# Delta mixer: the unit diagonal of the triangular inverse written by GpSimd ahead of time, its first level by one masked copy on DVE

## The chip, the cores and the metric

The kernel runs on one core of one Trainium2 chip, as a single program. The metric is the time of one execution on the device in microseconds (us). Three runs of the kernel before gave 3978.43 us as their median (3974.97 to 3980.59).

## What is computed

Four layers are added onto a residual stream `x` of 2 x 1024 rows of 512 values: a decay mixer, a gated feed-forward block with 2:4 sparsity, the delta mixer, and the feed-forward block again. The change touches the delta mixer alone, which is this part of the reference:

```python
def step(S, xs):
    qt, kt, vt, gt, bt = xs
    S = S * jnp.exp(gt)[..., None, None]
    kv = jnp.einsum('bhk,bhkv->bhv', kt, S)
    delta = (vt - kv) * bt[..., None]
    S = S + jnp.einsum('bhk,bhv->bhkv', kt, delta)
    o = jnp.einsum('bhk,bhkv->bhv', qt * scale, S)
    return (S, o)
```

The kernel doesn't walk this token by token. It cuts the tokens into chunks of 128 and solves the dependence of the deltas within one chunk as a triangular system. For that it needs the inverse of a unit lower triangular 128 x 128 matrix for each chunk and value head. It builds the (transposed) inverse `Tt` by doubling: with the diagonal and the first off-diagonal entries of 2 x 2 blocks in place, six more levels join blocks of 2, 4, 8, 16, 32 and 64 rows.

## The kernel before, in words

The function `delta_mixer` walks eight key heads. Under each key head, eight chunks (two batches side by side) are worked off in four pairs, so there are 32 pairs. One pair holds two flights, A (the even chunk) and B (the odd one), with buffers of their own. A flight handles four systems at once (`U = 4`: 2 batches x 2 value heads), so `f.At` and `f.Tt` are 128 x 512. Each engine has an instruction list of its own, written by hand, and they meet only at semaphores. An engine works its list strictly in order, so a wait holds up all that stands behind it.

In a pair, for each flight f:

- PE makes decays, transposes keys and values (`tokens`, L1759 and L1762), multiplies keys with queries (`products`, L1769), and DVE builds `f.Pt` (`within_chunk`, L1527) and then, in `matrices`, the system `f.At` in four steps (L1537).
- Before the change, `matrices` goes on with two DVE operations over 128 x 512: L1541 multiplies `At` by the mask `joins[:, 0]` into `Tt`, and L1544 adds the identity. `joins[:, 0]` is nonzero only at the entries that join row pairs, that is at every second column of `Tt`.
- Then come the levels. In level i, PE transposes `Tt` (`turn_back`, L1781), ACT copies that to `f.T` (L1281, L1283), PE multiplies (`level_x`, L1792), ACT copies (L1292), PE multiplies (`level_y`, L1806), and DVE puts the new blocks into `Tt` with a masked copy (`level`, L1555; mask `new_part`, source in PSUM, in runs of 2 elements at i = 0, then 4, 8, 16 and 32; the last level is a plain copy, L1552).
- At the end, `solve` (L1824) multiplies with `Tt` and raises `pd`. It is the last reader of `Tt` in that chunk. DVE then makes `d_end` (L1569), PE updates the state and makes the output, DVE gates it (L1585, L1589), ACT squares it (L1314), DVE scales (L1593, L1595), GpSimd raises to the power -0.5 (`rsqrt_of_output`, L1153), DVE applies it (L1599, L1602).

The two flights are interleaved. The part of PE's list around the change is, in this order: `tokens(A)`, the first half of the next chunk's q and k projection for A (L1734), `project_out` of the last B (L1854), `products(A)`, `decays(B)`, `tokens(B)`, the second half of that projection (L1734, 8 matmuls), **`turn_back(A, 0)`**, `products(B)`, `level_x(A, 0)`, a projection piece, `level_y(A, 0)`, a piece, `turn_back(A, 1)`, a piece, `level_x(A, 1)`, a piece, **`turn_back(B, 0)`**. `products(B)` also waits for the four squares of B's keys and queries on ACT (L1264). DVE's list there is: `add_up(B)` of the last pair (L1610, waits for `project_out`), `within_chunk(A)`, `matrices(A)`, factors and scales of B (L1497 to L1520), `level(A, 0)`, `within_chunk(B)`, `matrices(B)`, `level(A, 1)`, `level(B, 0)`.

GpSimd's list of a pair is `masked_decay(A)` (L1141), `rsqrt_of_keys(A)` (L1148), the same for B, `chunk_of_x` for B and for A (L1130), `rsqrt_of_output(A)`, `rsqrt_of_output(B)` (L1153).

The semaphore `T` counts the steps of `Tt`, `TN` per chunk: 8 before (two of `matrices`, six levels).

## Time and profile before

| what | value |
|---|---|
| median of three runs | 3978.43 us (3974.97 to 3980.59) |
| the profiled execution: time, span | 3979.25 us, 3977.5 us |
| PE matmul busy, share of the span | 3679.3 us, 93% |
| PE weight load busy | 2912.3 us, 73% |
| DVE busy | 2155.0 us, 54% |
| ACT busy | 1703.8 us, 43% |
| GpSimd busy | 500.7 us, 13% |

How to read it: the weight load of a matmul (PEld) overlaps the matmul before it, so the two rows are not added. PE is busy nearly all of the span, so a stretch of the program gets shorter only where PE stands still in it. The busy shares of DVE, ACT and GpSimd say only that they have room on average. The delta mixer's 32 pairs lie between about 1030 and 3350 us of the span. An ordinary pair takes 69 us. Idle time in a row stands in brackets, with the engine and line that ended it; "issue" is a gap for which the profile shows no releaser.

### The profile page before, as it was taken

The numbers are of one execution on the slowest core, as the hardware profiler recorded it, in microseconds if no ns is written. First come the engines' busy times: TensorE is split into PE (matmuls) and PEld (weight loads), VectorE is DVE, ScalarE is ACT, GpSimd is POOL, SyncE is SP. The second block draws the span as 40 slices with busy tenths as digits, with TensorE's granted clock in tenths as the row PEclk, the third lists the DMA queues.
The fourth block names the chain that finished last, engine by engine and source line by source line (L and its number), as shares of the span: only waits on it lengthen the run. The fifth ranks groups of instructions, "written<-read, shape, count | busy, mean of one in ns | idle before, by whom it ended". The sixth has DMA issues, their size and how long they took to land. (4 is left out here: it accounts for less than half of the span.)

```text
span 3977.5 us, 57381 instructions
## 1 busy us (share of the span) xinstructions
PE 3679.3 (93%) x19830; PEld 2912.3 (73%) x19830; DVE 2155.0 (54%) x4759; ACT 1703.8 (43%) x4092; POOL 500.7 (13%) x342
## 2 busy tenths in 40 slices
PE   5997999996899999999999999999999997799998
PEld 2434787883778778788788787787787885687787
DVE  6773555553564554554655645645545554455454
ACT  3342223221554554555555545545545543322321
POOL 1123003000011111111110111101101100301200
PEclk8998999998999999999999999999999999899999
DMA  4003103012000000000000000000000000212110
GB/s 155 22 21 117 43 32 126 33 36 89 17 1 0 23 1 1 23 1 1 23 1 1 23 1 1 23 1 1 23 1 1 17 11 27 102 42 85 64 53 32
DMA packets 56731, 126.25 MB, mean 32 GB/s; under 512 B 2864, under 2 KB 4016, under 8 KB 55472
## 3 DMA queue, kind: packets, MB, share of 16 engines
q1 hardware_dynamic: 56496, 123.26, 8.7%
q8 instruction: 130, 2.13, 0.2%
q14 instruction: 105, 0.86, 0.1%
HBM read 98.09 MB, written 25.17 MB: 31 GB/s over the span
## 5 line engine op out<-in xcount | busy, mean ns | idle before, releaser
L1734 PE MATMUL banks<-b_x_cur,b_w_cur 128*128 128x256 f32 x2048 | 526.4, 386 | 7.9 <-ACT b_w_cur L1196 7.1
L1555 DVE COPY_PREDICATED b_Tt<-b_new_part,banks 128x256 f32<-128x256 uint8 x320 | 157.8, 493 | 672.6 <-PE banks L1806 672.6
L895 PE MATMUL banks<-f_x_hi,f_w_hi 128*128 128x512 f32 x1024 | 408.5, 399 | 38.8 <-ACT f_silu L764 20.3
L895 PE MATMUL banks<-f_x_lo,f_w_hi 128*128 128x512 f32 x1024 | 406.6, 397 | 0.0
L895 PE MATMUL banks<-f_x_hi,f_w_lo 128*128 128x512 f32 x1024 | 406.4, 397 | 0.0
L1734 PEld LDWEIGHTS banks<-b_x_cur,b_w_cur 128*128 128x128 f32 x2048 | 356.3, 191 | 48.5 <-issue 8.4
L1292 ACT COPY b_em<-banks 128x256 f32<-128x256 f32 x320 | 120.5, 377 | 547.5 <-PE banks L1792 547.5
L1792 PE MATMUL banks<-b_T,b_At 128*128 128x128 f32 x2560 | 345.5, 278 | 0.5 <-ACT b_T L1283 0.5
L1806 PEld LDWEIGHTS banks<-b_Tt,b_em 128*128 128x128 f32 x2560 | 332.0, 191 | 17.6 <-ACT b_em L1292 1.1
L1471 DVE SCALAR_TENSOR_TENSOR b_conv<-b_raw,b_taps,b_conv 128x256 f32<-128x256 f32 x768 | 335.0, 501 | 9.6 <-ACT b_conv L1233 9.6
L1806 PE MATMUL banks<-b_Tt,b_em 128*128 128x128 f32 x2560 | 338.0, 275 | 0.9 <-ACT b_em L1292 0.6
L1792 PEld LDWEIGHTS banks<-b_T,b_At 128*128 128x128 f32 x2560 | 314.0, 192 | 11.2 <-ACT b_T L1281 6.5
L830 DVE TENSOR_TENSOR f_h<-banks,f_silu 128x512 f32<-128x512 f32 x128 | 87.1, 690 | 433.2 <-PE banks L895 343.6
L1743 PE MATMUL banks<-b_w_cur,b_x_cur 128*128 128x256 f32 x1024 | 264.0, 382 | 2.4 <-ACT b_raw L1226 2.4
L895 PEld LDWEIGHTS banks<-f_x_hi,f_w_hi 128*128 128x128 f32 x1024 | 197.0, 192 | 86.8 <-ACT f_silu L764 22.9
L1854 PE MATMUL banks<-b_o_cur,b_em_i 128*128 128x512 f32 x512 | 236.5, 605 | 12.6 <-ACT b_em_i L1320 12.6
L895 PEld LDWEIGHTS banks<-f_x_hi,f_w_lo 128*128 128x128 f32 x1024 | 196.9, 192 | 42.3
L895 PEld LDWEIGHTS banks<-f_x_lo,f_w_hi 128*128 128x128 f32 x1024 | 197.0, 192 | 41.6
L1781 PE MATMUL banks<-b_ident,b_Tt 128*128 128x128 f32 x1280 | 203.5, 282 | 23.0 <-DVE b_Tt L1544 12.9
L764 ACT ACTIVATE f_silu<-banks 128x512 f32<-128x512 f32 x128 | 76.4, 599 | 322.2 <-PE banks L895 322.2
L925 PE MATMUL banks<-f_w_hi,f_k_hi 128*128 128x512 f32 x512 | 204.2, 399 | 6.6 <-DVE f_k_lo L852 6.6
L1153 POOL TENSOR_TENSOR b_rn<-b_ssq_eps,b_mhalf 128x4 f32<-128x4 f32 x64 | 64.4, 1007 | 1155.5 <-DVE b_ssq_eps L1595 1155.5
(256 smaller groups left out, 6623.2 us busy)
## 6 DMA issues: line engine op xcount, KB each, us to landing
f_x_tok<-rows SPq DMA_DIRECT2D x16, 1024.0 KB, 7.3
b_w_load<-in_b_qkvz SPq DMA_DIRECT2D x8, 1536.0 KB, 7.2
f_stage<-in_ffn_gate SPq DMA_DIRECT2D x8, 1024.0 KB, 6.5
f_stage<-in_ffn_up SPq DMA_DIRECT2D x8, 1024.0 KB, 7.5
f_stage<-in_ffn_down SPq DMA_DIRECT2D x8, 1024.0 KB, 4.9
f_x_res<-rows SPq DMA_DIRECT2D x8, 1024.0 KB, 5.6
f_part<-f_x_res SPq DMA_DIRECT2D x8, 1024.0 KB, 4.3
f_x_res<-f_part SPq DMA_DIRECT2D x8, 1024.0 KB, 5.6
```

The costliest lines, as they stand in the source:

```text
L830: dve.tensor_tensor(h[:, r, :], up_ps[:, r % 2, :], silu[:, r % 2, :], ALU.mult).then_inc(s_h, 1)
L895: mm = pe.matmul(bank, w[:, b, kind, cols], x[:, k, :], start=(k == 0 and i == 0), stop=(k == KD - 1 and i == 2))
L925: mm = pe.matmul(out_ps[i // 2][:, i % 2, :], k[:, r, toks], w[:, b, DOWN, r * D:(r + 1) * D], start=(b == 0 and r == 0 and j == 0), stop= ...
L1292: act.copy(half(f.X, i + 1, 0), half(f.wide, i + 1, 0)).then_inc(f.s["X"], 1)
L1471: dve.scalar_tensor_tensor(f.conv[:, i, :, :], raw[:, i, :, tap:tap + P], taps[:, i, tap:tap + 1], f.conv[:, i, :, :], ALU.mult, ALU.add). ...
L1555: dve.copy_predicated(half(f.Tt, i + 1, 1), new_part[:, i, :].rearrange("p (a n) -> p a n", n=LEVELS[i + 1]), half(f.right, i + 1, 1)).the ...
L1734: mm = pe.matmul(bank[i][:, 2 * part:2 * part + 2, :], w_cur[:, k, col:col + P], f.x_cur[:, k, :, :], start=(k == 0), stop=(k == KD - 1))
L1743: mm = pe.matmul(bank[0][:, 2 * b:2 * b + 2, :], f.x_cur[:, k, b, :], w_cur[:, k, 4 * P:6 * P], start=(k == 0), stop=(k == KD - 1))
L1781: mm = pe.transpose(f.left[:, u, :], f.Tt[:, u, :], ident[:, :])
L1792: mm = pe.matmul(f.wide[:, u, :], f.At[:, u, :], f.T[:, u, :], start=True, stop=True)
L1806: mm = pe.matmul(f.right[:, u, :], f.X[:, u, :], f.Tt[:, u, :], start=True, stop=True)
L1854: mm = pe.matmul(out, f.xnT[:, 2 * b + i, :], o_cur[:, i, :], start=(i == 0), stop=(i == 1))
```

## The change

GpSimd writes the identity into all four systems of `f.Tt` as soon as the previous chunk's `solve` has read it (`unit_diagonal`, twice in a pair, each ahead of the flight's `rsqrt_of_output`; for the first chunks ahead of the first pair). It raises a new semaphore `diag`. In `matrices`, DVE waits for `diag` and copies the every-second-column entries of `At` into `Tt` under a new mask `first_part` (one `copy_predicated` of 256 elements per partition, in runs of one element, source in SBUF). The multiply and the add are gone. The mask is made once at the start. `TN` falls to 7, and the two waits that count by it move by one.

```diff
-    TN = 2 + LV
+    TN = 1 + LV
...
+        first_part = sb("first_part", [P, U * P // 2], U8)
...
+            pool.tensor_copy(first_part[:, :].rearrange("p (u k) -> p u k", u=U),
+                             joins[:, 0, :].rearrange("p (u k s) -> p u k s", u=1, s=2)[:, :, :, 1].to_broadcast([P, U, HP])
+                             ).then_inc(s["mask"], 1)
...
+            def unit_diagonal(f, m):
+                pool.wait_ge(f.s["pd"], m)
+                pool.sem_inc(s["gate"], 1)
+                pool.tensor_copy(f.Tt[:, :, :], ident[:, :].rearrange("p (u t) -> p u t", u=1).to_broadcast([P, U, P])
+                                 ).then_inc(f.s["diag"], 1)
...
+                unit_diagonal(A, m + 1)
                 rsqrt_of_output(A, m)
+                unit_diagonal(B, m + 1)
                 rsqrt_of_output(B, m)
...
+            for f in flights:
+                unit_diagonal(f, 0)
             pair(0, 0)
...
                 dve.wait_ge(f.s["atm"], U * (m + 1))
-                dve.wait_ge(f.s["pd"], m)
-                dve.tensor_tensor(f.Tt[:, :, :], f.At[:, :, :], joins[:, 0:1, :].to_broadcast([P, U, P]),
-                                  ALU.mult).then_inc(f.s["T"], 1)
-                dve.wait_ge(f.s["T"], TN * m + 1)
-                dve.tensor_tensor(f.Tt[:, :, :], f.Tt[:, :, :],
-                                  ident[:, :].rearrange("p (u t) -> p u t", u=1).to_broadcast([P, U, P]),
-                                  ALU.add).then_inc(f.s["T"], 1)
+                dve.wait_ge(f.s["diag"], m + 1)
+                dve.sem_inc(s["dve_gate"], 1)
+                dve.copy_predicated(half(f.Tt, 0, 1), first_part[:, :].rearrange("p (a n) -> p a n", n=1),
+                                    half(f.At, 0, 1)).then_inc(f.s["T"], 1)
...
-                pe.wait_ge(f.s["T"], TN * m + 2 + i)
+                pe.wait_ge(f.s["T"], TN * m + 1 + i)
```

## Rows read from the trace of the kernel before

**Rows 1.** Waits of PE's weight loads, delta mixer: waited for, total us, times, longest.
```profile
PEld banks L1845 <- DVE b_em L1602: 33.9, 31, 1.1
PEld banks L1759 <- DVE b_acc L1610: 28.1, 31, 1.3
PEld banks L1781 <- DVE b_Tt L1544: 20.5, 30, 0.8
PEld banks L1781 <- issue: 10.8, 34, 2.3
```

**Rows 2.** Timeline of one ordinary pair, flight A: start, duration, engine, line, [idle <- releaser].
```profile
1474.41 1.60 PEld L1734 LDWEIGHTS banks<-b_x_cur,b_w_cur 128*128 128x128 f32 x8
...
1475.21 0.69 DVE L1541 TENSOR_TENSOR b_Tt<-b_At,b_joins 128x512 f32<-128x512 f32 x1
...
1475.93 0.69 DVE L1544 TENSOR_TENSOR b_Tt<-b_Tt,b_ident 128x512 f32<-128x512 f32 x1
1476.01 0.27 ACT L1264 ACTIVATION_READ_ACCUMULATOR b_junk<-banks 128x1 f32 x1
...
1476.68 0.42 PEld L1781 LDWEIGHTS banks<-b_ident,b_Tt 128*128 128x128 f32 x4 [0.67 <-DVE b_Tt L1544]
```

**Rows 3.** The same timeline, the pair before it, flight B.
```profile
1411.74 0.73 PEld L1734 LDWEIGHTS banks<-b_x_cur,b_w_cur 128*128 128x128 f32 x4
...
1411.85 0.69 DVE L1544 TENSOR_TENSOR b_Tt<-b_Tt,b_ident 128x512 f32<-128x512 f32 x1
...
1412.66 0.42 PEld L1781 LDWEIGHTS banks<-b_ident,b_Tt 128*128 128x128 f32 x4 [0.18 <-issue]
```

**Rows 4.** The same timeline, the last pair, first flight A, then flight B.
```profile
3307.23 0.69 DVE L1544 TENSOR_TENSOR b_Tt<-b_Tt,b_ident 128x512 f32<-128x512 f32 x1
...
3308.03 0.72 PEld L1781 LDWEIGHTS banks<-b_ident,b_Tt 128*128 128x128 f32 x4 [2.29 <-issue]
...
3316.97 0.69 DVE L1544 TENSOR_TENSOR b_Tt<-b_Tt,b_ident 128x512 f32<-128x512 f32 x1
...
3317.77 0.42 PEld L1781 LDWEIGHTS banks<-b_ident,b_Tt 128*128 128x128 f32 x4 [0.97 <-issue]
```

**Rows 5.** Single lines: count, duration in ns (least/median/most); masked copies, ACT's copies.
```profile
L1555 DVE COPY_PREDICATED b_Tt<-b_new_part,banks x320: 424/434/730, 1042.8 to 3342.9; 128x256 f32<-128x256 uint8 x160
...
L1292 ACT COPY b_em<-banks x320: 372/373/398, 1040.9 to 3340.2; 128x256 f32<-128x256 f32 x160
```

**Rows 6.** Timeline: a masked copy with runs of 2 elements, level 0 of flight A.
```profile
1408.82 0.73 DVE L1555 COPY_PREDICATED b_Tt<-b_new_part,banks 128x256 f32<-128x256 uint8 x1 [1.62 <-PE banks L1806]
```

**Rows 7.** Groups of GpSimd: busy us, mean ns | idle before.
```profile
L1130 POOL COPY b_x_cur<-b_xT 128x1024 f32<-128x1024 f32 x64 | 66.6, 1042 | 608.9 <-PE banks L1743 608.9
```

**Rows 8.** Timeline at the end of a pair, after `solve` of A, then around that of B.
```profile
1518.59 0.69 DVE L1569 TENSOR_TENSOR b_d_end<-banks,b_dcc 128x512 f32<-128x512 f32 x1 [1.63 <-PE banks L1824]
...
1526.73 1.01 POOL L1153 TENSOR_TENSOR b_rn<-b_ssq_eps,b_mhalf 128x4 f32<-128x4 f32 x1 [27.09 <-DVE b_ssq_eps L1595]
...
1527.63 0.69 DVE L1569 TENSOR_TENSOR b_d_end<-banks,b_dcc 128x512 f32<-128x512 f32 x1 [0.97 <-PE banks L1824]
...
1528.42 0.69 DVE L1602 TENSOR_TENSOR b_em<-b_rhs,b_rnq 128x512 f32<-128x512 f32 x1
...
1529.65 1.12 DVE L1579 SCALAR_TENSOR_TENSOR b_state<-b_state,b_cur,banks 128x128 f32<-128x128 f32 x4 [0.53 <-PE banks L1838]
...
1530.45 0.47 PEld L1845 LDWEIGHTS banks<-b_ident,b_em 128*128 128x128 f32 x4
```

**Rows 9.** Timeline: DVE and GpSimd side by side on SBUF.
```profile
1405.60 1.04 POOL L1130 COPY b_x_cur<-b_xT 128x1024 f32<-128x1024 f32 x1
...
1405.68 0.97 DVE L1510 SCALAR_TENSOR_TENSOR b_brk<-b_cur,b_rr 128x4 f32<-128x4 f32 x1 [1.12 <-POOL b_rr L1148]
```

**Rows 10.** Timeline: ACT's cast of a contiguous piece, then of one with a stride.
```profile
362.65 1.91 ACT L734 CAST f_w_hi<-f_stage 128x2048 fp32r<-128x2048 f32 x1 [5.04 <-DMA f_stage<-in_ffn_down]
...
368.25 3.83 ACT L734 CAST f_w_hi<-f_stage 128x2048 fp32r<-128x2048 f32 x1 [1.78 <-DMA f_stage<-in_ffn_gate]
```

**Rows 11.** One pair: its us, busy us of PE, PEld, DVE, ACT, POOL, then granted PE clock.
```profile
1472.00:1541.00 69.00, 66.21 (x433) 55.80 (x433) 37.53 (x97) 34.60 (x95) 6.32 (x6) 1.00 0.00 0
```

More of the change, by code:

```diff
@@ L1053, in __init__ @@
                     "cur", "silu", "zact", "ss", "sse", "rr", "scal", "gU", "dt", "em", "emm",
-                    "ktok", "vtok", "ktoks", "vtoks", "kqs", "qss", "at", "atm", "pt", "T0",
+                    "ktok", "vtok", "ktoks", "vtoks", "kqs", "qss", "at", "atm", "pt", "T0", "diag",
                     "T", "Tps", "px", "X", "py", "rhs", "pd", "d", "pod", "dend", "ps", "o", "xf", "sqs",
@@ L1539, in matrices @@
                 dve.wait_ge(f.s["atm"], U * (m + 1))
-                dve.wait_ge(f.s["pd"], m)
-                dve.tensor_tensor(f.Tt[:, :, :], f.At[:, :, :], joins[:, 0:1, :].to_broadcast([P, U, P]),
-                                  ALU.mult).then_inc(f.s["T"], 1)
-                dve.wait_ge(f.s["T"], TN * m + 1)
-                dve.tensor_tensor(f.Tt[:, :, :], f.Tt[:, :, :],
-                                  ident[:, :].rearrange("p (u t) -> p u t", u=1).to_broadcast([P, U, P]),
-                                  ALU.add).then_inc(f.s["T"], 1)
+                dve.wait_ge(f.s["diag"], m + 1)
+                dve.sem_inc(s["dve_gate"], 1)
+                dve.copy_predicated(half(f.Tt, 0, 1), first_part[:, :].rearrange("p (a n) -> p a n", n=1),
+                                    half(f.At, 0, 1)).then_inc(f.s["T"], 1)
             def level(f, m, i):
                 dve.wait_ge(f.s["py"], LV * m + i + 1)
-                dve.wait_ge(f.s["T"], TN * m + 2 + i)
+                dve.wait_ge(f.s["T"], TN * m + 1 + i)
                 if i == LV - 1:
```

## The prediction

> **What bounds the kernel now.** I read the busy time by stretch first. In an ordinary pair of the delta mixer PE's matmuls are busy 66.2 of 69 us at a granted clock of 1.00, which is 2.4 GHz, while DVE, ACT and GpSimd have 31 us and more to spare [rows 11]. So PE's in-order list sets the time, and 1 us taken from DVE is worth only what PE stands still for it. Second, I read the waits of PE's weight loads, since that row shows gaps which the modelled matmul ends partly cover [rows 1]. Three waits on DVE are large, 33.9, 28.1 and 20.5 us. The third is the one for `Tt` of `matrices`, 30 times. Third, I read the timeline around it [rows 2]. PE's projection loads end at 1476.01, and the transposes of `turn_back(A, 0)` start at 1476.68, 0.06 us after L1544 has ended (1475.93 + 0.69 = 1476.62). PE lies idle for 0.67 us there.
>
> Flight B has a smaller gap that the profile files under "issue": loads end at 1412.47, L1544 at 1412.54, the transposes start at 1412.66 [rows 3]. Is that a wait for `Tt`? In the last pair, where no projection fills PE, the same transposes had been idle for 0.97 us and start 0.11 us after the end of L1544 (3317.66, 3317.77) [rows 4]. In the ordinary pair it is 0.12 us. The delay is the same, so I take B's 0.18 us as a wait for `Tt`. The group "L1781 <- issue" has 34 members with 10.8 us in total and a longest of 2.3 [rows 1]; 30 x 0.18 = 5.4 us of it are these.
>
> **What the change takes off DVE.** From the start of L1541 to the end of L1544 pass 1476.62 - 1475.21 = 1.41 us [rows 2]. In its place stands one masked copy of 256 elements whose duration c no row shows, since it has runs of one element and both data operands in SBUF. I add 0.05 us (my estimate; the two starts of rows 2 lie 0.72 us apart for a 0.69 us operation, 0.03 of overhead) for the semaphore step in front. `Tt` is ready earlier by s = 1.41 - 0.05 - c = 1.36 - c.
>
> Bounds for c. Masked copies of the same size take 0.43 us as a median [rows 5], and the one with runs of 2 takes 0.73 us, the longest of all [rows 5, 6]. Level 0 of each flight, 64 of the 320, has such runs; the other four levels have runs of 4 to 32. That is 0.30 us more for 128 runs than for 64. ACT's copy with the same runs of 2 from the same memory goes from 0.372 to 0.398 us at most [rows 5], so the price lies in the DVE copy. What does a run of one cost?
> - Below: if the 0.30 us comes from PSUM as the source, a source in SBUF has none of it, and c = 0.43.
> - Middle: the nearest SBUF row is ACT's cast of 2048 elements read with a stride of four elements, 3.83 us against 1.91 us for the contiguous one, or 0.94 ns more per element [rows 10]. For 256 elements that is 0.24 us on one operand, 0.49 us on source and destination: c = 0.67 to 0.92.
> - Above: if the price is one per run, 0.73 us for 128 runs less a fixed part of 0.43 - 256/0.96 ns = 0.16 gives 4.5 ns a run, and 256 runs give c = 0.16 + 1.14 = 1.30. (One element per 1/0.96 ns: 512 elements take 0.69 us [rows 2], 256 take 0.43 [rows 5], and 256 more cost about 0.26.)
>
> I take c = 0.73, the row of the same instruction whose runs are closest, and between the cases of SBUF. So s = 0.63 us.
>
> A page says something on this. The Trainium skill, Vector Engine (DVE) Microarchitecture Reference, section 5.2, states that a port keeps its full rate only for runs of two or more adjacent 4-byte words on an 8-byte boundary, and lists 2.50 ns per element for a destination, or both sources, that step every element. By it the copy would cost the fixed part and 256 x 2.5 ns, about 0.80 us, an estimate. It would also let runs of 2 go free, and the row shows that they don't (0.73 against 0.43 us, rows 6 and 5), with the reservation that those read PSUM, which the page's table does not cover.
>
> **What of it reaches PE.** Flight A: the gap is 0.67 us, and in an unbroken stream a group's loads start up to 0.03 us after the last one's end, so at most 0.64 can go. With s = 0.63, A gives 0.63. Next late is `products(B)`, behind the transposes: it waits for ACT's squares, whose last row ends at 1476.28 (1476.01 + 0.27) [rows 2]. With the transposes at 1476.05 it would be reached at about 1476.44, so the squares are 0.16 us early. The slack need not be the same in every pair; between nothing and the whole gain I take 0.03 us off per pair, nearer to the row: 0.60. Flight B: DVE reaches `matrices(B)` relative to `level(A, 0)`, hence relative to PE, so A's gain shifts both, and B's own s = 0.63 covers its gap of 0.18 less 0.03: 0.15 us. Everything later in the pair is released by PE's own results and moves along with it; the waits on L1602 and L1610 [rows 1] stay as they are, as chains that start and end on PE. Ordinary pairs: 30 x (0.60 + 0.15) = 22.5 us.
>
> The last pair has PE idle for 2.29 us before A's transposes and 0.97 us before B's [rows 4]. Each gains s: 2 x 0.63 = 1.3 us. The first pair, which no row here covers, can give 0 to 0.6 for A; I take nothing, and 0.15 for B. Sum: 22.5 + 1.3 + 0.15 = 24 us.
>
> **What it adds.** GpSimd gets two copies of 128 x 512 a pair. From 1.04 us for 1024 elements [rows 7] each is 0.53 us or a little less, 34 us in all, on an engine busy for 6.3 of 69 us in a pair [rows 11]. The wait for `pd`: behind `unit_diagonal(A)` stand `rsqrt_of_output(A)` and all the rest of GpSimd's list. `pd` of A comes at about 1518.5 (DVE's L1569, released by it, starts at 1518.59), and L1153 of A starts at 1526.73 after 27 us of idling [rows 8]: 7 us of cover. `pd` of B comes at about 1527.6 (the L1569 that it releases starts at 1527.63), so B's copy runs from 1527.75, when L1153 of A ends, to 1528.3, and L1153 of B comes some 7 us later. DVE's new wait for `diag` has all of DVE's list queued behind it, and PE's transposes wait for that. But A's copy is done at 1519.1, and `matrices(A)` of the next pair comes to it at 1475.21 + 69 = 1544 at the earliest [rows 2]; B's is done at 1528.3 and wanted at about 1411.1 + 2 x 69 = 1549 [rows 3]. That is 25 and 21 us of cover.
>
> Contention: DVE and GpSimd do get in each other's way. L1510, 4 elements wide, takes 0.97 us instead of 0.16 when GpSimd's copy runs [rows 9]. The new copy of A meets L1569, which has one operand in PSUM. That of B meets L1599 and L1602, both with two operands in SBUF; L1602 starts at 1528.42 [rows 8], so the copy can hold the two for some 0.1 us. Behind them DVE waits for PE for 0.53 us anyway (L1579), and PE takes `xn` only at 1530.45, 1.3 us after it is ready [rows 8]. Bounds: nothing, and 0.53 us a pair (17 us in all) if that cover did not exist. I take nothing. The mask, made once, and the two early copies cost under 0.5 us at the start of the mixer, partly under ACT's weight copy: 0 to 0.5, I take 0.2.
>
> **The sum**: 3979.25 - 24 + 0.2 = 3955.4, say 3955 us. The profiled execution lies 0.8 us above the median of the runs, so in terms of the median it is 3954 to 3955.
>
> **Rivals.**
> 1. The masked copy is dearer, as two strided operands in SBUF: c = 0.92. Then s = 0.44, A 0.44, B 0.15, 30 x 0.59 + 0.9 + 0.15 = 19 us: 3960. For it speaks that no row shows a run of one. The skill's 0.80 us lies between this and the forecast. Chance 0.25.
> 2. One price per run: c = 1.30, s = 0.06, and PE gets 2 x 0.06 x 32 = 4 us: 3975, within 0.2% of before. For it: halving the run doubled the runs and cost 0.30 us. Against it: runs of 4 and of 32 cost the same. Chance 0.10.
> 3. PE's gap is taken over by another wait. If `products(B)` found the squares late by the whole of A's gain, only B's 0.15 and the last pair's 1.3 would be left: 30 x 0.15 + 1.3 = 6 us, 3973. Against it is the 0.16 us of slack in rows 2. Chance 0.06.
> 4. Slower: the masked copy pays the price per run on its destination (c = 1.30) and the stride price of the cast, 0.24 us, on its source as well: c = 1.54. From c = 1.36 on the copy is slower than the two operations it replaces. At 1.54 `Tt` is 0.18 us later than now, and PE, which already waits for it on both flights, loses that twice in every pair: 2 x 0.18 x 32 = 12 us, 3991. For and against it speaks what does for rival 2. Chance 0.05.
> 5. It doesn't do what it says (GpSimd's copies land on the path through contention, 17 us lost of 24): 3972. Chance 0.04.
>
> **How the numbers follow.** The forecast has 0.50: c up to 0.8, 3951 to 3958. With c = 0.43, s = 0.93 helps only the last pair (0.6 us) and the capped A by 0.04 x 30: 3953. If the squares never bind and both gaps go whole, 30 x 0.85 is 25.5 and the time 3951. Below that I leave 4 us for the scatter of runs, 3947. Upward the range takes in rival 1 and its scatter to 3967. What is left out is rivals 2 to 5 for the most part, 0.2. A measurement of this kernel can tell about 0.2%, 8 us. Faster by more holds the forecast, rival 1 and part of 3 and 5: 0.80. Within 0.2%: 0.14. Slower: 0.06.
>
> **What would show it.** The masked copy's duration in its own row decides rivals 1, 2 and 4. The wait of L1781's loads for `Tt` of `matrices` should fall from 20.5 us to under 1, B's "issue" gap should vanish, and the waits on L1602 and L1610 should stay near 34 and 28 us. A new wait of L1769 on ACT would be rival 3. A wait of DVE on GpSimd at the new line, or L1569 and L1602 longer than 0.69 us, would be rival 5. An ordinary pair should take 68.25 us instead of 69. The prediction is wrong if c exceeds 1.1 us, or if PE's other waits grow by what this one loses.

## The result and the profile after

The changed kernel takes 3962.28 us as the median of five runs (3957.31 to 3962.85), against 3979.66 us for five runs of the kernel before beside them: a ratio of 0.9953 with a 95% interval of 0.9939 to 0.9966. A second set of five runs of the same kernel gave 3962.24 us (3955.56 to 3964.25). The change gains 17.4 us. The forecast was a gain of 24 and 3955 us, in a range from 3947 to 3967.

The diff moves lines: L1537 is now L1551, L1555 is L1566, L1602 is L1613, L1610 is L1621, L1734 is L1745, L1759 is L1770, L1769 is L1780, L1781 is L1792, L1792 is L1803, L1806 is L1817, L1824 is L1835, L1845 is L1856. The masked copy of `matrices` is L1556 and GpSimd's copy is L1145. Where this text names a line of before, it says so.

First the busy times of the profiled execution (3957.31 us, span 3955.5), then the waits of PE's weight loads in the delta mixer (waited for, total us, times, longest), which answer to rows 1:

```profile
PE 3666.2 (93%) x19830; PEld 2912.4 (74%) x19830; DVE 2110.6 (53%) x4695; ACT 1701.9 (43%) x4092; POOL 540.9 (14%) x409
```

```profile
PEld banks L1856 <- DVE b_em L1613: 34.2, 31, 1.1
...
PEld banks L1770 <- DVE b_acc L1621: 27.6, 31, 1.3
...
PEld banks L1792 <- issue: 2.6, 3, 1.8
...
PEld banks L1792 <- DVE b_Tt L1556: 0.7, 2, 0.4
```

The wait for the `Tt` of `matrices`, 20.5 us on 30 occasions before [rows 1], is down to 0.7 us on 2. The "issue" group of the transposes fell from 10.8 to 2.6 us. The two large neighbours stayed where they were (34.2 for 33.9, 27.6 for 28.1). So the rows of waits lost 28 us, and the time lost 17. Part of that difference is the view's: it leaves out gaps under 0.15 us, and such gaps remain (0.13 us in the pair of flight A below). All gaps ahead of the transposes' loads together sum to 66.4 us before and 45.2 after, which is 21.2 us less. The rest of the difference is the first lesson of this case.

The masked copy's own row, with what DVE waited for before it, and the group of GpSimd's copies:

```profile
L1556 DVE COPY_PREDICATED b_Tt<-b_first_part,b_At x64: 728/735/985, 1031.2 to 3294.0; 128x256 f32<-128x256 uint8 x64
its engine sat idle before it (us, times) until:
  DVE b_At L1551: 11.9, 64
```

```profile
L1145 POOL COPY b_Tt<-b_ident 128x512 f32<-128x512 f32 x64 | 39.1, 611 | 642.1 <-PE banks L1835 641.3
```

c is 0.735 us. DVE never waited for GpSimd at that line, it waited for its own L1551, 0.19 us each time.

One wait did take the place of another, in the first pair. There the idle time of the loads ahead of A's transposes fell from 1.94 us (at 1038.33) to 0.45 us, and `products(B)` behind them then waited for ACT's squares:

```profile
1034.01 1.10 PE L1780 MATMUL banks<-b_qkv 128*128 128x256 f32 x4 [1.26 <-ACT b_junk L1278]
```

So the first loads of `level_x` came only 0.17 us earlier there (4.86 us behind the start of the projection's loads before, 4.69 after). In the other pairs no wait at that place exceeds 0.3 us.

**Where the time went.** As a yardstick that the scatter of the other stages doesn't touch I take the distance from the first to the last weight load of `level_x`. First the row of before, then that of after (least/median/most ns, first and last start in us):

```profile
L1792 PEld LDWEIGHTS banks<-b_T,b_At x2560: 186/192/337, 1039.7 to 3339.7; 128*128 128x128 f32 x197
```

```profile
L1803 PEld LDWEIGHTS banks<-b_T,b_At x2560: 186/192/192, 1034.7 to 3316.7; 128*128 128x128 f32 x197
```

That is 2300.0 and 2282.0 us: 18.0 us less. The profiled executions lie 21.9 us apart. 5.0 us of that arose ahead of the first load (1039.7, 1034.7) and -1.0 us behind the last. This start scatters from 1033.0 to 1042.5 over the runs below (probe aside, which has more work ahead of it), and by 5.0 us between two executions of the changed kernel itself (1034.7 and, in after_again, 1039.7), so I don't count it as the change's.

Now flight A in an ordinary pair. The first fence is before (the matmuls of the transposes and one load group, which rows 2 don't have), the second after; start, duration, engine, line:

```profile
1476.68 0.66 PE L1781 MATMUL banks<-b_ident,b_Tt 128*128 128x128 f32 x4 [0.27 <-DVE b_Tt L1544]
...
1477.07 0.73 PEld L1769 LDWEIGHTS banks<-b_qkv 128*128 128x128 f32 x4
```

```profile
1466.88 1.12 DVE L1551 SCALAR_TENSOR_TENSOR b_At<-banks,b_ncc,b_em 128x128 f32<-128x128 f32 x4
...
1467.24 1.60 PEld L1745 LDWEIGHTS banks<-b_x_cur,b_w_cur 128*128 128x128 f32 x8
...
1468.18 0.74 DVE L1556 COPY_PREDICATED b_Tt<-b_first_part,b_At 128x256 f32<-128x256 uint8 x1 [0.19 <-DVE b_At L1551]
...
1468.97 0.46 PEld L1792 LDWEIGHTS banks<-b_ident,b_Tt 128*128 128x128 f32 x4
...
1469.40 0.73 PEld L1780 LDWEIGHTS banks<-b_qkv 128*128 128x128 f32 x4
```

Measure both from the start of the projection's loads (1474.41 before, rows 2; 1467.24 after). The transposes' first load comes 2.27 us behind it before and 1.73 us after, 0.54 earlier. The next group, `products`, comes 2.66 and 2.16 us behind it, 0.50 earlier. Of an idle gap of 0.67 us PE got back about 0.50. The pair is typical: over the 31 pairs that have a projection there, the median distance from its first load to that of `products` fell from 2.65 to 2.17 us.

Flight B, again before and then after:

```profile
1484.09 0.73 PEld L1734 LDWEIGHTS banks<-b_x_cur,b_w_cur 128*128 128x128 f32 x4
1485.01 0.42 PEld L1781 LDWEIGHTS banks<-b_ident,b_Tt 128*128 128x128 f32 x4 [0.18 <-issue]
1485.40 0.75 PEld L1806 LDWEIGHTS banks<-b_Tt,b_em 128*128 128x128 f32 x6
```

```profile
1475.98 0.73 DVE L1556 COPY_PREDICATED b_Tt<-b_first_part,b_At 128x256 f32<-128x256 uint8 x1 [0.18 <-DVE b_At L1551]
...
1476.45 0.73 PEld L1745 LDWEIGHTS banks<-b_x_cur,b_w_cur 128*128 128x128 f32 x4
...
1477.21 0.58 PEld L1792 LDWEIGHTS banks<-b_ident,b_Tt 128*128 128x128 f32 x4
...
1477.75 0.86 PEld L1817 LDWEIGHTS banks<-b_Tt,b_em 128*128 128x128 f32 x7
```

The transposes' first load moved from 0.92 to 0.76 us behind the projection's, but the group after it stands at 1.31 before and at 1.30 after (the medians over 31 pairs are 1.305 and 1.304). The gap of 0.18 us is gone from the row and PE gained nothing: before, the four loads followed each other closely (0.42 us), now they are spread over 0.58 us. I read this so: the loads run ahead of the matmuls, and a gap between loads is lost time only where it is longer than that lead. The rows of the matmuls agree. Before, the ordinary pair of flight A has its transposes' matmuls idle for only 0.27 us where the loads were idle for 0.67, and those of flight B have no gap that the profile lists. These ends are modelled, and the measured 0.50 lies between the two.

Pair by pair, the distance between the first `level_x` loads of neighbouring pairs fell by 0.25 to 0.74 us, mostly by 0.50 (72.36 to 71.87, 74.61 to 74.11). Over the first 30 such distances that makes 15.4 us.

The last pair gave 2.7 us. The windows of 3 us with its first `level_x` group, before and then after (window, us, busy of PE, PEld, DVE, ACT, POOL, granted PE clock):

```profile
3309.00:3312.00 3.00, 3.00 (x13) 2.50 (x12) 0.67 (x6) 0.59 (x1) 0.30 (x1) 0.61 0.00 0
```

```profile
3288.00:3291.00 3.00, 2.44 (x19) 2.04 (x18) 0.67 (x6) 1.75 (x6) 0.37 (x1) 1.00 0.07 26
```

Before, PE stood idle for 2.29 us [rows 4], and then the granted clock was 0.61 over this window, so for part of it the 1.2 GHz level. After, it was idle for 1.76 us and kept 1.00. About 1.1 of the 2.7 us are the two shortened waits (2 x 0.53), the rest is the clock. Whether the clock goes down there isn't the change's doing alone: it did in seven of fourteen profiled executions (before, b_only, b_only_pad, short_copy, halo, halo_again, probe), with waits of the loads from 1.46 to 2.29 us, and stayed up in the other seven, with 1.76 to 1.95. I treat these 1.5 us as scatter.

### The profile page after: what moved, and what is told of

Its sections match the earlier page's. It is cut to its first block and busy times, and to the rows that moved or that the text cites. A ratio compares the mean times of both kernels' runs of the same rounds, so it can differ in the third digit from the quotient of the medians.

```text
span 3955.5 us, 57420 instructions
## 1 busy us (share of the span) xinstructions
PE 3666.2 (93%) x19830; PEld 2912.4 (74%) x19830; DVE 2110.6 (53%) x4695; ACT 1701.9 (43%) x4092; POOL 540.9 (14%) x409
## 5 line engine op out<-in xcount | busy, mean ns | idle before, releaser
L1745 PE MATMUL banks<-b_x_cur,b_w_cur 128*128 128x256 f32 x2048 | 526.5, 386 | 7.9 <-ACT b_w_cur L1210 7.1
L1566 DVE COPY_PREDICATED b_Tt<-b_new_part,banks 128x256 f32<-128x256 uint8 x320 | 157.4, 492 | 685.0 <-PE banks L1817 685.0
L1745 PEld LDWEIGHTS banks<-b_x_cur,b_w_cur 128*128 128x128 f32 x2048 | 356.3, 191 | 48.5 <-issue 8.4
L1803 PE MATMUL banks<-b_T,b_At 128*128 128x128 f32 x2560 | 345.1, 278 | 0.5 <-ACT b_T L1297 0.5
L1817 PEld LDWEIGHTS banks<-b_Tt,b_em 128*128 128x128 f32 x2560 | 332.0, 191 | 17.8 <-ACT b_em L1306 1.3
L1817 PE MATMUL banks<-b_Tt,b_em 128*128 128x128 f32 x2560 | 338.1, 275 | 0.9 <-ACT b_em L1306 0.6
L1803 PEld LDWEIGHTS banks<-b_T,b_At 128*128 128x128 f32 x2560 | 313.5, 192 | 10.9 <-ACT b_T L1295 6.3
L1792 PE MATMUL banks<-b_ident,b_Tt 128*128 128x128 f32 x1280 | 200.8, 279 | 12.4 <-DVE b_Tt L1566 6.3
L1754 PEld LDWEIGHTS banks<-b_w_cur,b_x_cur 128*128 128x128 f32 x1024 | 180.0, 190 | 32.7 <-issue 17.6
```

What stands on the lines that cost most here:

```text
L1566: dve.copy_predicated(half(f.Tt, i + 1, 1), new_part[:, i, :].rearrange("p (a n) -> p a n", n=LEVELS[i + 1]), half(f.right, i + 1, 1)).the ...
L1745: mm = pe.matmul(bank[i][:, 2 * part:2 * part + 2, :], w_cur[:, k, col:col + P], f.x_cur[:, k, :, :], start=(k == 0), stop=(k == KD - 1))
L1754: mm = pe.matmul(bank[0][:, 2 * b:2 * b + 2, :], f.x_cur[:, k, b, :], w_cur[:, k, 4 * P:6 * P], start=(k == 0), stop=(k == KD - 1))
L1792: mm = pe.transpose(f.left[:, u, :], f.Tt[:, u, :], ident[:, :])
L1803: mm = pe.matmul(f.wide[:, u, :], f.At[:, u, :], f.T[:, u, :], start=True, stop=True)
L1817: mm = pe.matmul(f.right[:, u, :], f.X[:, u, :], f.Tt[:, u, :], start=True, stop=True)
```

## The experiments

All comparisons below go by the yardstick (first to last weight load of `level_x`; 2300.0 before, 2282.0 after) and by the median time with its ratio to the kernel before.

| run | yardstick, us | median, us | ratio (95%) |
|---|---|---|---|
| after, after_again | 2282.0, 2282.9 | 3962.28, 3962.24 | 0.9953, 0.9957 |
| a_only | 2287.8 | 3968.17 | 0.9973 (0.9963 to 0.9984) |
| b_only | 2303.7 | 3986.35 | 1.0016 (1.0006 to 1.0025) |
| b_only_pad | 2306.6 | 3984.69 | 1.0011 (1.0001 to 1.0020) |
| short_copy | 2283.2 | 3964.24 | 0.9961 (0.9947 to 0.9975) |
| late_a, late_b | 2287.2, 2282.6 | 3967.11, 3966.51 (one run each) | |
| once | 2282.4 | 3964.18 | 0.9968 (0.9956 to 0.9981) |
| once_halo | 2274.8 | 3955.70 | 0.9945 (0.9929 to 0.9962) |
| halo, halo_again | 2276.5, 2276.6 | 3956.72, 3957.12 | 0.9940, 0.9936 |
| probe | 2289.4 | 3990.28 (one run) | |

**Is the gain capped by what PE had to lose, or by c?** short_copy makes the masked copy cheaper by 0.30 us. It copies runs of 4 instead of runs of 1, and so leaves out the first level of the inverse.

```diff
-dve.copy_predicated(half(f.Tt, 0, 1), first_part[:, :].rearrange("p (a n) -> p a n", n=1),
-                    half(f.At, 0, 1))
+dve.copy_predicated(half(f.Tt, 2, 1), new_part[:, 1, :].rearrange("p (a n) -> p a n", n=4),
+                    half(f.At, 2, 1))
```

> The masked copy of matrices takes runs of 4 elements (another mask, other columns), so the first level of the inverse is left out and the copy should take 0.43 us instead of 0.735. Tt is then ready 0.30 us sooner on both flights. Theory 1 (PE had 0.49 us to lose at A, which the masked copy already gives back whole): 2281.5 to 2282 us, the last pair alone gains up to 0.6. Theory 2 (what is gained is limited by how early Tt is ready, 0.52 us of a 0.64 us gap): about 0.1 us per pair more, 2278 to 2279 us. Rival (the price of 0.73 us is not that of short runs): the copy stays at 0.73 us.

```profile
L1556 DVE COPY_PREDICATED b_Tt<-b_new_part,b_At x64: 428/436/624, 1038.7 to 3302.7; 128x256 f32<-128x256 uint8 x64
```

The copy took 0.436 us, 0.30 less, and PE got none of it. The thirty distances between the first 31 pairs sum to 2182.5 us against 2182.2, and the median distance from the projection to `products` is 2.17 us in both. The yardstick, 2283.2 us against 2282.0, differs by the last pair, where the clock fell here. With c = 0.735 the change had already taken all that this wait cost PE.

**And from the other side: when does the wait bite again?** late_a puts a spare addition of 256 elements (0.42 us) ahead of the masked copy in flight A, late_b in flight B.

```diff
+                if f.i == 0:
+                    dve.tensor_tensor(spare[:, 0, :], spare[:, 1, :], spare[:, 1, :], ALU.add).then_inc(s["spare"], 1)
                 dve.wait_ge(f.s["diag"], m + 1)
```

> The changed kernel with one addition of 256 elements per partition on a spare tile between At and the masked copy, in flight A alone; Tt of A is ready 0.3 to 0.45 us later. Theory 1 (PE has no slack at A and starts the transposes 0.05 us after Tt): nearly all of it shows, 9 to 14 us on the yardstick, 2291 to 2296 us against 2282.0. Rival (PE is limited elsewhere in the pair): under 3 us.

> The same addition in flight B alone. Theory 1 (Tt of B is ready 0.49 us ahead of the weight loads, and another 0.16 us are covered by the matmuls in the pipe): nothing, 2281 to 2283 us. Theory 2 (the prediction: each gap between B's weight loads is time lost): nothing either while it stays under 0.49 us, so the run shows the slack, and with b_only it bounds what B was worth. Rival: as much as late_a.

The timeline of late_a, an ordinary pair, has:

```profile
1470.88 1.12 DVE L1552 SCALAR_TENSOR_TENSOR b_At<-banks,b_ncc,b_em 128x128 f32<-128x128 f32 x4
...
1472.03 0.42 DVE L1557 TENSOR_TENSOR b_spare<-b_spare 128x256 f32<-128x256 f32 x1
...
1472.38 0.73 DVE L1559 COPY_PREDICATED b_Tt<-b_first_part,b_At 128x256 f32<-128x256 uint8 x1
...
1473.16 0.42 PEld L1797 LDWEIGHTS banks<-b_ident,b_Tt 128*128 128x128 f32 x4 [0.32 <-DVE b_Tt L1559]
```

The masked copy starts 0.38 us behind the end of L1552 (1472.00) instead of 0.18: the addition took the place of the 0.18 us in which DVE only waited for its own result, so the copy came just 0.20 us later, not 0.42. That is why my expectation was too high. The wait is back in PE's rows with 0.32 us, but PE lost 5.2 us in 32 pairs, 0.16 each: less than the row's gap, as in the main result. In flight B the same addition cost 0.6 us in all, so B does have room for these 0.20 us.

**One flight at a time.** a_only keeps the old multiply and add in flight B (the diff below); b_only keeps them in flight A (its condition is `f.i == 0`).

```diff
+                if f.i == 1:
+                    dve.tensor_tensor(f.Tt[:, :, :], f.At[:, :, :], joins[:, 0:1, :].to_broadcast([P, U, P]),
+                                      ALU.mult).then_inc(f.s["two"], 1)
...
+                    dve.tensor_tensor(f.Tt[:, :, :], f.Tt[:, :, :],
+                                      ident[:, :].rearrange("p (u t) -> p u t", u=1).to_broadcast([P, U, P]),
+                                      ALU.add).then_inc(f.s["T"], 1)
+                    return
```

> The masked copy in flight A alone; flight B goes back to multiply and add (GpSimd's diagonal stays for both). Yardstick: the stretch from the first to the last weight load of level_x, 2300.0 us before and 2282.0 us after, 18.0 us less. Theory 1 (PE's matmuls really stood still only at A's place; B's 0.18 us gap between weight loads was covered by matmuls still in the pipe): nearly all of it, 2282 to 2283 us. Theory 2 (the prediction: both gaps counted, A 0.60 and B 0.15 of every 0.75 us): a fifth is missing, 2285 to 2286 us.

> The masked copy in flight B alone; flight A goes back to multiply and add. Theory 1: 2299 to 2300 us on the same yardstick (2300.0 before), only the last pair can gain, and no difference in the time. Theory 2: 30 x 0.15 us and 0.6 us less, 2295 us.

The signs came out as the theory has it (A carries the gain, B gives none), the sizes didn't. a_only gained 12.2 us on the yardstick and not 17 to 18. b_only lost 3.7 us, where its flight A is that of before. Both have a stop that neither before nor after has. The first fence is from the waits of PE in a_only, the second the timeline of a_only around the masked copy of flight B's level 4, the third the same place in after:

```profile
PE banks L1802 <- DVE b_Tt L1574: 4.6, 15, 0.8
```

```profile
1442.98 1.05 PE L1825 MATMUL banks<-b_Tt,b_em 128*128 128x128 f32 x8
...
1444.60 0.44 DVE L1574 COPY_PREDICATED b_Tt<-b_new_part,banks 128x256 f32<-128x256 uint8 x1 [2.15 <-PE banks L1825]
```

```profile
1434.63 1.05 PE L1817 MATMUL banks<-b_Tt,b_em 128*128 128x128 f32 x8
...
1435.87 0.44 DVE L1566 COPY_PREDICATED b_Tt<-b_new_part,banks 128x256 f32<-128x256 uint8 x1 [1.76 <-PE banks L1817]
```

In a_only the copy starts 0.57 us behind the end of the matmuls that it waits for (1444.03), in after 0.19 us behind (1435.68). The instructions there are the same, and DVE was idle in both. PE then stops for some 0.3 us at the transposes behind it, in 14 to 16 pairs, which is 4.5 to 5 us. Without it a_only comes to about 2283 and b_only to about 2299, and both sizes fit. The distances around the transposes don't contain the stop, and they say the same. From the projection to the group behind the transposes it is 2.17 us in flight A of a_only, as in after, and 2.65 in flight A of b_only, as in before; in flight B it is 1.31 us in a_only and 1.30 in b_only, with or without the masked copy. So what is this stop? DVE's list in these two kernels differs from those of before and after at `matrices` of one flight only, but all that follows stands at another place in it. To see whether the place of instructions in that list matters, b_only_pad has 20 semaphore increments ahead of DVE's work in the mixer and is else b_only:

```diff
+            for _ in range(20):
+                dve.sem_inc(s["dve_gate"], 1)
```

> b_only with 20 semaphore steps put into DVE's list once, ahead of the first pair. b_only came out at 2303.6 us or more on the yardstick where 2300 were expected: in every second pair DVE started the masked copy of the fifth level of flight B 0.38 us after PE's matmuls were done, idle until then, where it takes 0.19 us elsewhere. Theory of the place of the instructions (the loops of DVE's list lie otherwise in memory, and one of its instructions comes late): the stop moves or goes, and the stretch changes by 3 to 6 us. Theory of a dependence (the mixed form makes something late by itself): it stays as it is, within 0.5 us.

The stop is gone from that place (0.8 us on one occasion, as in before), and another has come up where the kernel didn't have it. This is `tokens` behind `add_up`, the line that is L1770 in after, with 27.7 us in b_only:

```profile
PEld banks L1780 <- DVE b_acc L1629: 32.9, 31, 1.8
```

The stretch got no shorter: the thirty distances between pairs sum to 2202.0 us against 2202.1 in b_only. That the yardstick is 2306.6 and not 2303.7 is the last pair again, where the granted clock was 0.56 over 15 us (3305 to 3320) against 0.89 in b_only (3313 to 3328). Twenty increments, done long before, moved a stop from one instruction of DVE to another (27.7 us of waits there in b_only, 32.9 here).

The run probe, made for another question (below), shows it once more, and without a mixed form. Its pairs are those of the changed kernel, only DVE's list is longer ahead of them. Yet the thirty distances sum to 2188.2 us, 6.0 more than in after, and the transposes' loads (L1792 in after) wait 6.0 us longer for the masked copies of the levels:

```profile
PEld banks L1837 <- DVE b_Tt L1611: 39.6, 96, 1.2
```

In after that row has 33.6 us on 96 occasions. That the place in the list matters is shown. Why an instruction comes late there isn't: no row shows what DVE does in that time. For this change it means that the yardstick of the single-flight kernels was a coarse instrument, off by 5 us, and that a small part of any difference between two builds may be such a stop.

**Do GpSimd's copies cost anything?** once makes them for the first chunks only and has DVE wait for `pd` instead. The expectation says that nothing needs to be written again. That is wrong: outside the diagonal blocks of 2 the old `Tt` stays, so once leaves out the clearing of the inverse between chunks.

```diff
-                unit_diagonal(A, m + 1)
                 rsqrt_of_output(A, m)
-                unit_diagonal(B, m + 1)
...
-                dve.wait_ge(f.s["diag"], m + 1)
+                dve.wait_ge(f.s["diag"], 1)
+                dve.wait_ge(f.s["pd"], m)
```

> GpSimd writes the unit diagonal only ahead of the first pair, and no longer in every pair (nothing later overwrites it, since every level writes only its own masked entries). 62 copies of 0.5 us, 33 us of GpSimd's time, are gone. Theory 1 (they were free, lying under idle time of GpSimd and meeting no operation that matters): 2282.0 us and no difference to the changed kernel. Rival (contention of the copies with DVE's operations costs PE up to 0.15 us a pair): 2277 us.

2282.4 us against 2282.0: 64 copies on GpSimd, 39 us of its time, cost nothing (the expectation counts 62; the line ran 66 times in after and twice in once). In the changed kernel DVE's operations near them kept their length too, L1580, which all 64 overlap, at 0.691 us as a median, and L1613:

```profile
L1613 DVE TENSOR_TENSOR b_em<-b_rhs,b_rnq x64: 691/692/694, 1085.0 to 3342.5; 128x512 f32<-128x512 f32 x64
```

**What does the masked copy pay for?** probe runs ten DVE operations of 256 elements in SBUF, three times each, ahead of the first pair of the changed kernel. The patterns are "stepped" (every second run of n elements) or "packed" (256 adjacent elements).

```diff
+                probe(dve.copy_predicated(stepped(probe_to, 1), m_(1), stepped(probe_from, 1)))
+                probe(dve.copy_predicated(packed(probe_to, 1), m_(1), stepped(probe_from, 1)))
+                probe(dve.copy_predicated(stepped(probe_to, 1), m_(1), packed(probe_from, 1)))
+                probe(dve.copy_predicated(packed(probe_to, 1), m_(1), packed(probe_from, 1)))
+                probe(dve.copy_predicated(stepped(probe_to, 2), m_(2), stepped(probe_from, 2)))
...
+                probe(dve.copy_predicated(packed(probe_to, 2), m_(2), stepped(probe_from, 2)))
+                probe(dve.copy_predicated(stepped(probe_to, 4), m_(4), stepped(probe_from, 4)))
+                probe(dve.tensor_copy(stepped(probe_to, 1), stepped(probe_from, 1)))
+                probe(dve.tensor_tensor(stepped(probe_to, 1), stepped(probe_from, 1), stepped(probe_from, 1), ALU.add))
```

> Ten forms of one DVE operation over 256 elements per partition, one after the other and three times over, on scratch tiles ahead of the mixer's pairs. Masked copies, both tiles in SBUF: runs of 1 in steps of two on both sides (the form of the change, 0.735 us), on the source alone, on the destination alone, on neither; runs of 2 on both, on the destination, on the source; runs of 4 on both; then a plain copy and an addition with runs of 1 in steps of two. Theory of a price per single-element or two-element run on the destination: both, destination alone and runs of 2 on the destination take 0.73, the rest 0.43. Theory of the source: the mirror image. Theory of the mask (its runs of 1 or 2 bytes): all forms with runs of 1 and 2 take 0.73, also packed on both sides, and the plain copy and the addition take 0.43 or less. Theory that two strided operands add up: 0.73 for both, 0.58 for one.

In the order of the diff, without the sixth (stepped destination alone, runs of 2), which took 0.726 us (ns least/median/most):

```profile
L1499 DVE COPY_PREDICATED b_probe_to<-b_first_part,b_probe_from x3: 725/727/727, 1004.9 to 1018.6; 128x256 f32<-128x256 uint8 x3
L1501 DVE COPY_PREDICATED b_probe_to<-b_first_part,b_probe_from x3: 445/445/446, 1005.8 to 1019.5; 128x256 f32<-128x256 uint8 x3
L1503 DVE COPY_PREDICATED b_probe_to<-b_first_part,b_probe_from x3: 725/726/727, 1006.4 to 1020.1; 128x256 f32<-128x256 uint8 x3
L1505 DVE COPY_PREDICATED b_probe_to<-b_first_part,b_probe_from x3: 444/445/445, 1007.2 to 1021.3; 128x256 f32<-128x256 uint8 x3
L1507 DVE COPY_PREDICATED b_probe_to<-b_first_part,b_probe_from x3: 727/727/727, 1007.8 to 1021.9; 128x256 f32<-128x256 uint8 x3
...
L1511 DVE COPY_PREDICATED b_probe_to<-b_first_part,b_probe_from x3: 445/445/446, 1009.6 to 1023.6; 128x256 f32<-128x256 uint8 x3
L1513 DVE COPY_PREDICATED b_probe_to<-b_first_part,b_probe_from x3: 428/428/429, 1010.2 to 1024.2; 128x256 f32<-128x256 uint8 x3
L1515 DVE COPY b_probe_to<-b_probe_from x3: 295/295/296, 1010.7 to 1024.8; 128x256 f32<-128x256 f32 x3
L1517 DVE TENSOR_TENSOR b_probe_to<-b_probe_from x3: 425/425/425, 1011.2 to 1025.2; 128x256 f32<-128x256 f32 x3
```

The destination alone decides. In runs of 1 or of 2 it costs 0.28 to 0.30 us, the same for both; from runs of 4 on, nothing; a stepped source costs nothing. It isn't PSUM (all of these are in SBUF), not the source, and not a price per run. A plain copy and an addition with the same every-second destination don't pay it. The Trainium skill (Vector Engine (DVE) Microarchitecture Reference, section 5.2) lists 2.50 ns per element for a destination that steps by 24 words at every element, which put c at an estimated 0.80 us. The row is 0.735, with a step of 2 words. The page also lets runs of two adjacent words go free; L1507 (0.727) doesn't agree. And its 2.50 ns, from another two-source operation, isn't found in the addition of L1517, which took 0.425, about the 0.42 of the contiguous spare addition in late_a.

**Can the next wait be taken?** With the wait for `Tt` gone, `tokens` behind `add_up` of the last chunk (L1770, 27.6 us) and `project_out` (L1856) are the largest in this part. In DVE's list `add_up(B)` stands behind `halo` (the convolution's first rows for the next chunk) and, where the key head changes, `head_taps`. halo moves both behind `matrices(A)`:

```diff
                 scales(A, m)
-                if turn:
-                    head_taps(h + 1)
-                elif not last:
-                    halo(2 * m + 2)
                 if not first:
                     add_up(B, m - 1, CHUNKS - 1 if start else c - 1)
                 within_chunk(A, m)
                 matrices(A, m)
+                if turn:
+                    head_taps(h + 1)
+                elif not last:
+                    halo(2 * m + 2)
```

> The changed kernel, computing all of it, with the copy of the halo moved from ahead of add_up(B) to behind matrices(A) on DVE. once_halo showed about 8 us less than once on the stretch of the yardstick. If that came from the halo alone, it is here again: about 2274 us against 2282.0, and 7 to 9 us less than the changed kernel in the time. If it came from an interplay with the missing copies of GpSimd, less than half of it.

> As once, and in DVE's list the copy of the halo (0.18 us; with a new head the reload of the taps) moves from ahead of add_up(B) to behind matrices(A). PE waits at tokens(B) for add_up(B) (27.6 us in all on the weight loads, 13.8 on the matmuls). Theory 1 (the matmuls' own gap is what counts, 0.28 us a pair, and add_up(B) starts when DVE gets to it): 0.1 to 0.25 us a pair, 4 to 8 us less, 2274 to 2278 us. Rival (add_up(B) is held by project_out(B) on PE and not by DVE's list): no more than 1 us less.

The waits of the weight loads in halo, and the masked copy's own row:

```profile
PEld banks L1770 <- DVE b_acc L1621: 16.9, 31, 1.3
...
PEld banks L1792 <- DVE b_Tt L1556: 7.3, 21, 0.5
```

```profile
L1556 DVE COPY_PREDICATED b_Tt<-b_first_part,b_At x64: 730/736/1147, 1037.1 to 3294.2; 128x256 f32<-128x256 uint8 x64
```

The wait for `add_up` fell by 10.7 us and the yardstick by 5.5. Of the difference 1.5 us are the clock, which fell in the last pair of halo: over the thirty distances between pairs halo is 7.1 us shorter (2175.2 for 2182.2). And part of it is a wait that came back, the one for the `Tt` of `matrices`, 0.7 us in after and 7.3 here. One of the pairs in which it did:

```profile
1545.05 1.27 POOL L1151 TENSOR_TENSOR b_em_i<-b_em,b_upto 128x512 f32<-128x512 f32 x1 [3.06 <-ACT b_em L1268]
...
1545.79 1.12 DVE L1556 COPY_PREDICATED b_Tt<-b_first_part,b_At 128x256 f32<-128x256 uint8 x1 [0.18 <-DVE b_At L1551]
...
1546.96 0.42 PEld L1792 LDWEIGHTS banks<-b_ident,b_Tt 128*128 128x128 f32 x4 [0.52 <-DVE b_Tt L1556]
```

The new order lets the masked copy of flight A run beside GpSimd's masked decay (L1151). In 21 pairs of halo the copy took 0.76 us or more, up to 1.15, each time beside L1151, and in just these pairs the transposes' loads waited longer (0.52 us above, 0.13 in a pair with a copy of 0.73). The changed kernel has two such copies. A next change would keep these two apart; that isn't tried here.

once_halo, which leaves out the clearing as once does, is 1.7 us shorter than halo on the yardstick; 1.5 us of that is the clock in the last pair, which fell in halo and not in once_halo. The direct comparison, both kernels on one chip:

> The kernel of the run halo again, beside the changed kernel on one chip, so that the two can be compared with each other and not over the kernel before alone. If what halo gained (5.5 us between the first and the last load of the levels, 2276.5 for 2282.0) belongs to its order of work, the time is 4 to 7 us under the changed kernel's of this call and some 23 us (0.6%) under the kernel before. If it was the scatter of two placements, the two come out within 3 us of each other.

> The changed kernel, word for word, as the comparison for halo_again. 3960 to 3964 us, 0.4 to 0.5% under the kernel before; 2282 us between the first and the last load of the levels.

halo_again took 3957.12 us (3948.25 to 3958.37), after_again 3962.24 (3955.56 to 3964.25), with 2276.6 and 2282.9 us on the yardstick. Together halo has nine runs from 3948.25 to 3958.93 with a median of 3957.12, the changed kernel ten from 3955.56 to 3964.25 with a median of 3962.26. So halo is 5.1 us (0.13%) faster by the medians. The two sets overlap, and the yardstick, 5.5 and 6.2 us less in two pairs of profiles, bears the gain out. Against the kernel before it is 22 us faster: the fastest kernel of this study that leaves nothing out.

## Why the prediction was right, and where its sizes were off

- **What bounds the kernel, and through what the change acts: right.** PE's list sets the time, the wait for the `Tt` of `matrices` was real, it is gone (20.5 to 0.7 us), and nothing took its place but in the first pair, from which the prediction took nothing for A. short_copy shows that the wait can give no more, late_a that PE feels it again as soon as it returns.
- **c = 0.73: right in size (0.735), partly for another reason.** I chose the row of the masked copy with runs of 2. probe shows why it fits: runs of 1 and of 2 in the destination cost the same. The middle case (stride on both operands), the price per run (rival 2) and rival 4, built on it, don't exist; my lower bound laid the 0.30 us on PSUM, and it isn't there either.
- **The semaphore step, 0.05 us: wrong.** DVE waited 0.18 to 0.19 us for its own L1551, where rows 2 and 3 have only about 0.03 between dependent operations (0.72 from start to start for 0.69). The masked copy's waits hang on a semaphore increment of their own ahead of it (`dve.sem_inc` in the diff), and that step costs 0.15 us more: in a_only flight B has the same two waits without the increment, and its L1556 starts 0.034 us behind L1551, where the masked copy of flight A starts 0.186 behind. s was 1.41 - 0.15 - 0.735 = 0.52 instead of 0.63.
- **Flight A, 0.60 us a pair: too high; 0.50 measured.** The step that failed was "at most 0.64 can go", read from the gap of the weight loads. The group after the gap moved by 0.50 (0.48 in the median). short_copy settles which bound was the sharper: with s larger by 0.30 us nothing more came. Had I got s right alone (0.52), A would have come out as 0.49, right by accident. The 0.03 us that I took off for the squares wasn't needed.
- **Flight B, 0.15 us: wrong, nothing.** I asked whether the gap of 0.18 us was a wait for `Tt`. It was. I didn't ask whether it cost PE anything. The group behind the transposes stands where it stood (1.305 and 1.304 us), so the gap lay within the lead of the loads over the matmuls.
- **Ordinary pairs, 22.5 us: 15.4 measured**, which is 30 x 0.51 for A and B's zero. This one term, 7.1 us too large, holds more than the whole miss of 6 us; the last pair gave 1.4 back.
- **The last pair, 1.3 us: 2.7 measured**, 1.1 of it the waits and 1.5 the clock. The prediction didn't think of the clock there.
- **GpSimd: right.** The copies took 0.61 us each instead of 0.53 (39.1 us in all for 34), nothing waited for them, and L1613 kept its 0.692 us. I had feared a hold of 0.1 us there; not even that shows. Rival 5 is out by once. What the prediction didn't look for is the masked copy beside GpSimd's older work: two of 64 took 0.96 and 0.985 us instead of 0.735, both beside L1151. That is too few to matter here, and it matters in halo.
- **Rival 3** (the squares take the wait over): it happened once, in the first pair, where `products(B)` waited 1.26 us for them. In the ordinary pairs it didn't.
- **Rival 1** (3960 us) gave a time nearer to the measured one than the forecast's, through s = 0.44. Its mechanism is refuted by c = 0.735; a time that fits doesn't prove the story behind it.
- **The pair's length.** The prediction wants "68.25 instead of 69" for an ordinary pair. An ordinary pair takes 72.4 to 74.6 us, and 71.9 to 74.1 after; 69 us was the width of the window in rows 11, which I took for a pair. In the cover of GpSimd's copies it stands too, where 3 to 5 us more only help. A slip without weight: the case "both gaps go whole" comes to 3979.25 - 25.5 - 1.3 - 0.15 + 0.2 = 3952.5 us, not 3951.

The sum with the measured terms: 15.4 + 2.7 = 18.1 us on the yardstick's stretch (18.0 read), and 17.4 between the medians.

## What to carry to other kernels

A gap between PE's weight loads isn't PE's loss. Read the distance from the group ahead of the gap to the group behind it, and hold it against a place where the same groups run without a gap: here 0.67 us of gap were worth 0.50, a gap of 0.32 was worth 0.16, and one of 0.18 nothing. And before a change is credited or blamed with less than 0.15%, measure the stretch that it touches between two fixed instructions: the stages ahead of it scattered by up to 9.5 us, by 5.0 between two executions of one kernel, and instructions added to an in-order list moved a stop of 5 us about.

## What was not expected of the hardware

- DVE's masked copy pays 0.28 to 0.30 us for 256 elements (1.1 ns each) when its destination comes in runs of 1 or 2 elements of 4 bytes, at the same rate for both, whatever its source. Plain copies (0.295 us in all) and additions (0.425) with the same destination don't.
- A semaphore increment that carries DVE's wait for its own last result, ahead of the masked copy, leaves DVE idle for 0.18 to 0.19 us; independent work of 0.42 us put there delays the copy by only 0.20.
- Some DVE instructions start 0.4 us later than the same ones in another build, in 14 to 16 of the pairs, with their inputs ready and the engine idle; moving DVE's list by 20 semaphore increments moves the place, and more instructions ahead of unchanged pairs brought such a stop in (probe, 6.0 us). The cause stays open.
- DVE's masked copy with both data operands in SBUF takes up to 1.15 us instead of 0.735 where it runs beside a 128x512 multiplication of GpSimd (L1151), in 21 of the 64 copies of halo (0.76 us or more). DVE's 128x512 operation with one operand in PSUM (L1580) kept its 0.691 us beside GpSimd's 128x512 copies.
- After an idle stretch of 1.5 to 2.3 us in PE's list the granted clock fell in seven of fourteen profiled executions (0.61 in the window of 3 us shown above) and stayed up in seven. It cost about 1.5 us where it fell, and 2.9 more in b_only_pad, where it stayed down longest. What decides it isn't shown here.
